# A graph attention layer: the three loop queues in another order, equal chunks, weights folded first

**Profile.** One profiled execution on the slowest core, in us unless ns is written; L12 is line 12 of the kernel. 1 busy time (PEld: TensorE's weight loads), 2 busy tenths in 40 slices (PEclk: granted clock), 3 DMA queues, 4 the chain that ended last, 5 costly groups with the idle time before them and its releaser, 6 DMA issues.

```text
span 3038.7 us, 54798 instructions
## 1 busy us (share of the span) xinstructions
PE 2493.1 (82%) x12807; PEld 1673.9 (55%) x12807; DVE 2179.7 (72%) x4912; ACT 1088.8 (36%) x3217; POOL 1642.0 (54%) x1673
## 2 busy tenths in 40 slices
PE   4877868888888888888888888888888888888875
PEld 3444435565555555555556555555556555555543
DVE  5555557777777777777777777777777777777754
ACT  1222223334333333334333433333333333343332
POOL 0000037766666665666666666666666666666552
PEclk9999978888888888888888888888888888888876
DMA  3555567766666666666666666666666666666675
GB/s 101 195 193 194 196 198 229 213 207 203 197 191 198 203 206 190 195 208 198 200 192 199 208 201 185 204 200 201 194 195 203 206 196 192 202 202 204 185 153 106
DMA packets 300607, 588.18 MB, mean 194 GB/s; under 512 B 73205, under 2 KB 182369, under 8 KB 300545
## 3 DMA queue, kind: packets, MB, share of 16 engines
q0 software_dynamic: 132000, 432.64, 49.8%
q1 hardware_dynamic: 128609, 97.58, 10.4%
q10 hardware_dynamic: 39984, 57.81, 5.4%
HBM read 486.15 MB, written 103.45 MB: 194 GB/s over the span
## 4 chain that ended last, share of the span: by engine, by line
PE 41%; issue 25%; DVE 18%; ACT 8%; DMA 5%; DVEq 1%; POOL 1%; ACTq 1%; SPq 0%; POOLq 0%
PE bank L682 14%; PE bank L657 12%; DVE prod L1160 8%; PE bank L586 3%; DMA kv<-x 3%; PE bank L699 2%; PE bank L643 2%; PE bank L627 2%; ACT scratch L890 2%; PE bank L590 2%; PE bank L700 2%; ACT onehot L857 2%; ACT tT L882 1%; DMA z_first<-sum_rows 1%; DVE ln L1269 1%
## 5 line engine op out<-in xcount | busy, mean ns | idle before, releaser
L530 POOL DMA_INDIRECT kv<-kv_rows,src_l x1650 | 1636.6, 992 | 1358.4 <-PE bank L682 527.9
L657 PE MATMUL bank<-qs,onehotT 128*128 128x256 bf16 x4923 | 777.8, 304 | 281.4 <-DVE prod L1160 281.4
L682 PE MATMUL bank<-kv,onehot 128*128 128x264 f32 x3240 | 942.8, 440 | 45.1 <-DVE kv L1252 45.0
L682 PEld LDWEIGHTS bank<-kv,onehot 128*128 128x128 f32 x3240 | 673.3, 220 | 186.0 <-issue 68.3
L657 PEld LDWEIGHTS bank<-qs,onehotT 128*128 128x128 bf16 x4923 | 477.0, 106 | 468.7 <-DVE prod L1160 307.0
L1160 DVE TENSOR_TENSOR prod<-kv,bank 128x512 f32<-128x512 f32 x872 | 561.9, 646 | 31.7 <-PE bank L657 27.7
L1242 DVE TENSOR_TENSOR kv<-kv 128x1024 f32<-128x1024 f32 (+1 forms) x432 | 497.1, 1151 | 32.3 <-DMA z_first<-sum_rows 32.3
L1167 DVE TENSOR_REDUCE score<-prod 128x32 f32<-128x1024 f32 (+1 forms) x436 | 501.8, 1151 | 3.9
L857 ACT ACTIVATE onehot<-bank 128x512 f32<-128x512 f32 (+1 forms) x432 | 242.7, 562 | 305.2 <-PE bank L627 305.2
L866 ACT ACTIVATE onehotT<-bank 128x512 bf16<-128x512 f32 (+1 forms) x440 | 237.6, 566 | 141.9 <-PE bank L643 141.9
L904 ACT ACTIVATE yy<-yy,ln 128x256 f32<-128x256 f32 x110 | 66.0, 600 | 610.5 <-DVE ln L1277 610.5
(11 more groups left out here) (191 smaller groups left out, 2223.0 us busy)
## 6 DMA issues: line engine op xcount, KB each, us to landing
kv<-kv_rows,src_l POOLq DMA_INDIRECT x1650, 4.0
kv_rows<-kv ACTq DMA_DIRECT2D x49, 512.0 KB, 2.8
qs<-q_rows SPq DMA_DIRECT2D x111, 192.0 KB
q_rows<-kv ACTq DMA_DIRECT2D x49, 384.0 KB, 2.6
sum_rows<-acc SPq DMA_DIRECT2D x108, 132.0 KB, 3.5
result<-yy SPq DMA_DIRECT2D x110, 128.0 KB
last_rows<-yy SPq DMA_DIRECT2D x110, 128.0 KB
xr<-res_rows SPq DMA_DIRECT2D x108, 128.0 KB, 3.5
```

What stands on the lines that cost most here:

```text
L530: pool.indirect_dma_start(out=kv[:, c.slot, g, 0:2 * D], out_offset=None, in_=kv_dram, in_offset=bass.IndirectOffsetOnAxis(ap=src_l[:, c.s ...
L657: last = nc.tensor.matmul(ps_q[(k.slot * NQ + q) % 3][:, (g - g0) * D:(g - g0 + 1) * D], onehotT[:, k.slot, g], qs[:, k.slot, part], start ...
L682: last = nc.tensor.matmul(ps_agg[:, 0:WC], onehot[:, g], kv[:, c.slot, g, D:D + WC], start=(g == 0), stop=(g == G - 1))
```

**Starting point.**

| what | before |
|---|---|
| time, median of 3 runs (lowest, highest) | 3043.17 us (3042.45, 3047.42) |
| the profiled execution's own time | 3040.43 us |
| its span | 3038.7 us |
| busy: TensorE, VectorE, ScalarE, GpSimd | 2493.1, 2179.7, 1088.8, 1642.0 us |
| granted TensorE clock, mean | 0.852 |
| gathers by GpSimd in the whole run | 1650 |

**Task.**

```python
k = (h @ Wk.T + bk).reshape(n, H, DK)
q = (h @ Wq.T + bq).reshape(n, H, DK)
v = (h @ Wv.T + bv).reshape(n, H, DK)
k = jnp.einsum('nhd,hde->nhe', k, rel_att)
v = jnp.einsum('nhd,hde->nhe', v, rel_msg)
score = jnp.einsum('ehd,ehd->eh', q[dst], k[src]) * rel_pri / sqrt_dk
m = jax.ops.segment_max(score, dst, num_segments=n)
ex = jnp.exp(score - m[dst])
z = jax.ops.segment_sum(ex, dst, num_segments=n)
attn = ex / z[dst]
agg = jax.ops.segment_sum(v[src] * attn[:, :, None], dst, num_segments=n)
trans = agg.reshape(n, D_OUT) @ Wa.T + ba
alpha = jax.nn.sigmoid(skip)
x = _layernorm(x + trans * alpha + h * (1.0 - alpha), axis=-1)   # h is x
```

**Change tried.** Every chunk but the last takes 1905 edges (200000 over 105, rounded up) where it took 1919 and the last one 424. The padded index arrays in HBM are rewritten as rows of 1922 words, one for each chunk, in which 15 filler and carried entries stand ahead of the edges, so that the carried slot is the 15th and last of its row (F = 14) and not the first. The main loop's instructions of TensorE, ScalarE and VectorE are put in another order; GpSimd's and SyncE's orders in the loop stay. In the setup, VectorE works out only what the offsets need and goes on to the folding; GpSimd builds the code tables and the offset tables, which ScalarE copies out of PSUM for it, and clears the state. The small bias loads move from SyncE to ScalarE's queue, and the padding and zeroing transfers behind the first two loads of x. In the projection loop VectorE makes the residual rows of the next tile ahead of the work on this one, and ScalarE's order is shifted in the same way. The diff, cut:

```diff
-    EC = C - 1
+    EC = -(-E // -(-E // (C - 1)))
     J = -(-E // EC)
+    F = C - 1 - EC
...
+    RW = C + 2
+    L = E - (J - 1) * EC + 1
...
@ sync: carry_sums
-                sp.wait_ge(gat[c.slot][0], c.landed(32))
+                sp.wait_ge(gat[c.slot][F // 2], c.landed(16 * PAIRS[F // 2][1]))
...
-                sp.dma_start(kv[0:1, c.slot, 0, D:2 * D], bass.AP(acc_dram.tensor, row, [[WC, 1], [1, D]]))\
+                sp.dma_start(kv[0:1, c.slot, F, D:2 * D], bass.AP(acc_dram.tensor, row, [[WC, 1], [1, D]]))\
...
@ gpsimd: setup
+            after(pool.tensor_tensor(wide, bc(nu[:, :], 1, G), bc(gsel[:, 0], 2, P), ALU.mult))
+            after(pool.tensor_tensor(wide, wide, bc(gsel[:, 1], 2, P), ALU.subtract))
+            after(pool.tensor_tensor(table_b[:, :, :], wide, bc(nu2[:, :], 1, G), ALU.add))
...
+            pool.wait_ge(tab_cp, 3)
+            after(pool.tensor_scalar(nb_t, iota_s, float(P), None, ALU.mult))
...
+            pool.memset(ys[:, :], -BIG).then_inc(tables, 1)
...
@ tensor: setup
-            pe.wait_ge(tables, 1)
-            pe.wait_ge(wts_in, N_WTS)
-            pe.wait_ge(fold_in, 1)
-
+            pe.wait_ge(wts_in, 16 * 4)
+            pe.wait_ge(rel_in, 16 * 2 * HPB)
+            pe.wait_ge(ident_rdy, 1)
             for k in range(4):
+                pe.wait_ge(fold_in, k + 1)
...
@ tensor: main loop
                     tails_T(c)
+                    onehot_unit(c, 0)
+                    onehot_unit(c, 1)
                     spread_q(n1, 3)
-                    onehot_unit(c, 0)
+                    carries_T(c)
                     spread_q(n1, 4)
-                    onehot_unit(c, 1)
-                    carries_T(c)
+                    onehot_unit(c, 2)
+                    onehot_unit(c, 3)
+                    codes_T(n2)
                     spread_q(n1, 5)
-                    onehot_unit(c, 2)
-                    codes_T(n2)
-                    onehot_unit(c, 3)
                     spread_q(n1, 6)
+                    onehotT_unit(n2, 0)
                     masks_T(n2)
-                    onehotT_unit(n2, 0)
+                    spread_q(n1, 7)
+                    onehotT_unit(n2, 1)
+                    finish_T(p, 3)
+                    onehotT_unit(n2, 2)
+                    spread_q(n2, 0)
+                    finish_mm(p)
                     aggregate(c, 0)
-                    finish_T(p, 3)
-                    onehotT_unit(n2, 1)
-                    spread_q(n1, 7)
+                    onehotT_unit(n2, 3)
                     aggregate(c, 1)
-                    finish_mm(p)
-                    onehotT_unit(n2, 2)
-                    onehotT_unit(n2, 3)
-                    spread_q(n2, 0)
                     aggregate(c, 2)
                     spread_q(n2, 1)
                     spread_q(n2, 2)
...
@ scalar: main loop
                     edge_codes(n2, c)
-                    copy_sums(p)
+                    statistics(c.plus(-2), c)
                     copy_onehot(c, 0)
-                    statistics(c.plus(-2), c)
+                    masks(n2, c)
                     copy_onehot(c, 1)
                     square_high(n2)
-                    masks(n2, c)
+                    copy_sums(p)
                     copy_onehot(c, 2)
-                    weights(c)
                     copy_codes(n2)
+                    link_masks(n2)
                     copy_onehot(c, 3)
-                    link_masks(n2)
                     copy_masks(n2)
                     copy_onehotT(n2, 0)
+                    weights(c)
+                    copy_onehotT(n2, 1)
+                    copy_tT(p)
+                    copy_onehotT(n2, 2)
                     layer_norm(c.plus(-2))
-                    copy_tT(p)
-                    copy_onehotT(n2, 1)
-                    copy_onehotT(n2, 2)
                     copy_onehotT(n2, 3)
...
@ vector: projection loop
+            def add_bias(t, ahead=True):
+                if ahead:
+                    residual_rows(t.next())
                 v.wait_ge(kv_mm, t.done(credit=2))
...
@ vector: weigh
-                if t == 0:
+                if t == F // 4:
                     mark["weigh"] = lapped(ins)
...
@ vector: main loop, the order before
-                    settle(c, count[0])
-                    forward(c); multiply(n1, 0); backward(c, c); multiply(n1, 1); squares(n2); sames(n2)
-                    scores(n1, 0); across(c, c); heads_a(n2); square_low(n2); multiply(n1, 2); carried(c)
-                    heads_b(n2, c); either(c); first_max(c); top(c, c); one_runs(n2); distance(c, c)
-                    multiply(n1, 3); scores(n1, 1); norm_a(p); weigh(c, 0); norm_b(c); first_weight(c, c)
-                    norm_c(p, c); weigh(c, 1); multiply(n1, 4); rstd_step(old, c, 0); multiply(n1, 5)
-                    rstd_step(old, c, 1); scores(n1, 2); rstd_step(old, c, 2); weigh(c, 2)
-                    rstd_step(old, c, 3); multiply(n1, 6); rstd_step(old, c, 4); multiply(n1, 7)
-                    residual(p); scores(n1, 3); weigh(c, 3)
@ and after (each multiply also gets the arguments c, seam)
+                    seam = count[0]
+                    sames(n2); multiply(n1, 0); forward(c, seam); multiply(n1, 1); backward(c, c); squares(n2)
+                    scores(n1, 0); rstd_step(old, c, 0); across(c, c); multiply(n1, 2); multiply(n1, 3)
+                    heads_a(n2); rstd_step(old, c, 1); square_low(n2); carried(c); norm_a(p)
+                    rstd_step(old, c, 2); one_runs(n2); either(c); norm_b(c); multiply(n1, 4)
+                    multiply(n1, 5); top(c, c); norm_c(p, c); distance(c, c); scores(n1, 1); weigh(c, 0)
+                    multiply(n1, 6); weigh(c, 1); heads_b(n2, c); weigh(c, 2); weigh(c, 3)
+                    rstd_step(old, c, 3); multiply(n1, 7); rstd_step(old, c, 4); scores(n1, 2)
+                    scores(n1, 3); residual(p); first_max(c); first_weight(c, c)
...
```

More of the change, by code:

```diff
@@ L226, in gnn_program @@
         wts_in = sem("wts_in")
+        rel_in = sem("rel_in")
+        bias_in = sem("bias_in")
+        ident_rdy = sem("ident_rdy")
+        tab_cp = sem("tab_cp")
+        cnt_rdy = sem("cnt_rdy")
         knots_in = sem("knots_in")
@@ L365, in _ @@
                     sp.dma_start(rfold[DK * q:DK * q + DK, k, :, DK * q:DK * q + DK],
[L366 to L382, removed]
+                                 rm.rearrange("(a q) d e -> q d a e", q=HPB)[q]).then_inc(rel_in, 16)
             def load_tile(t, base):
@@ L392, in _ @@
             load_tile(Tile2(0, 1), STEP)
+            for pad, arr in ((dst_pad, dst), (src_pad, src)):
+                sp.dma_start(bass.AP(pad.tensor, RW + F + 1, [[RW, J - 2], [1, EC + 2]]),
+                             bass.AP(arr.tensor, EC - 1, [[EC, J - 2], [1, EC + 2]])).then_inc(pads_in, 16)
+                sp.dma_start(bass.AP(pad.tensor, F + 2, [[RW, 1], [1, EC + 1]]),
+                             bass.AP(arr.tensor, 0, [[EC, 1], [1, EC + 1]])).then_inc(pads_in, 16)
+                sp.dma_start(bass.AP(pad.tensor, (J - 1) * RW + F + 1, [[RW, 1], [1, L]]),
+                             bass.AP(arr.tensor, (J - 1) * EC - 1, [[EC, 1], [1, L]])).then_inc(pads_in, 16)
+            sp.wait_ge(pad_tile, 2)
+            for k, pad in enumerate((dst_pad, src_pad)):
+                sp.dma_start(bass.AP(pad.tensor, 0, [[RW, 1], [1, F + 2]]), padi[0:1, k * T:k * T + F + 2])\
+                    .then_inc(pads_in, 16)
+                sp.dma_start(bass.AP(pad.tensor, RW, [[RW, J - 1], [1, F + 1]]), padi[0:J - 1, k * T:k * T + F + 1])\
+                    .then_inc(pads_in, 16)
+                sp.dma_start(bass.AP(pad.tensor, EP - TAIL, [[T, 16], [1, T]]), padi[0:16, k * T:(k + 1) * T])\
+                    .then_inc(pads_in, 16)
+            sp.wait_ge(zero_rdy, 1)
+            sp.dma_start(rows1(res_dram, N * D), zero_rows).then_inc(zeros_in, 16)
+            for k in range(2):
+                sp.dma_start(bass.AP(q_dram.tensor, N * QW + k * (QW // 2), [[QW, P], [1, QW // 2]]),
+                             zero_rows[:, 0:QW // 4].bitcast(BF16)).then_inc(zeros_in, 16)
             with sp.Fori(0, PL - 1) as i:
@@ L405, in load_chunk @@
             def load_chunk(c, s):
-                first = sp.value_load(base_i[0:1, bass.ds(s, 1)], min_val=0, max_val=EP - C - 2)
+                first = sp.value_load(base_i[0:1, bass.ds(s, 1)], min_val=0, max_val=EP - RW)
                 second = sp.snap(first + 1)
@@ L510, in _ @@
                                base=0, pattern=[[1, P]], channel_multiplier=-1).then_inc(consts, 1)
-            pool.memset(codes[:, :], 1.0).then_inc(consts, 1)
+            after(pool.memset(ident[:, :], 0.0))
+            pool.affine_select(out=ident[:, :], in_=ident[:, :], compare_op=ALU.not_equal, fill=1.0,
+                               base=0, pattern=[[-1, P]], channel_multiplier=1).then_inc(ident_rdy, 1)
+            pool.memset(zero_rows, 0.0).then_inc(zero_rdy, 1)
```

(144 more changed lines are left out.)

214 lines of the change are left out of this document (79 added, 135 removed).

**Predicted.** No engine is full; three in-order queues waiting for each other bound the chunk loop. Loop minus 354 us, folding about minus 20, projection minus 30, together minus 404 us: 2640 us, range 2500 to 2810.

**After the run.** New time over old: 0.8494, so faster.

| what | before | after |
|---|---|---|
| time, median of 4 runs (lowest, highest) | 3044.74 us (3042.45, 3047.42) | 2585.74 us (2573.01, 2600.11) |
| ratio, 95% interval | | 0.8494 (0.8446 to 0.8541) |
| span of the profiled execution | 3038.7 us | 2597.6 us |
| gathers | 1650 | 1605 |
| granted TensorE clock, mean | 0.852 | 0.916 |

The kernel became 459 us faster. The profiled execution is the longest of the four after, so the spans differ by 441 us only.

What follows compares the result with a forecast made beforehand.

Steps and rivals of the forecast that it cites:

- VectorE's stand of 3.08 us for ScalarE's square and of 1.89 us for the output product: Chunk loop: the new order takes both VectorE waits off, leaving 18.5 us of VectorE work a chunk.
- the carried row's late slot: Chunk loop: the carried row, now slot 14, is needed only at the last weighing, far behind its transfers; no separate size.
- the floor: Chunk loop: 15 gathers at 1.25 us on GpSimd make a chunk at least 18.8 us.
- the sum: Whole kernel: loop minus 354 us, earlier folding about 20 us, residual one tile ahead 30 us; together minus 404 us.
- the allowance for meshing: Chunk loop: three queues near 19 us rarely mesh, so a chunk was taken as 20.8 us.
- the turn that went: Chunk loop: equal chunks probably remove one turn of three, 35 turns for 36, 105 chunks priced against 108 at 23.5 us.
- folding the weights ahead of the tables: Ahead of the loop: folding starts at 40 us behind the tables; folding first saves about 20 us.
- making the residual rows one tile ahead in the projection: Projection ahead of the loop: x is freed earlier, 24 times about 1.2 us, or 30 us saved.
- The clock: TensorE throughout the loop: granted 0.85; one that stands less may be granted more, with no size given.

**Why the prediction was right.**

**What made the kernel faster.** The order of the three loop queues did most of it: with the old orders put back alone the kernel took 2869.9 us against 2585.7, so 284 of the 459 us are theirs, and a chunk took 23.4 us against 20.7. The equal chunks with the carried slot last are the next: with the old chunks put back alone it took 2670.0 us, 84 us more. The stages ahead of the loop gave 63 us by the traces; that was not run by itself. The three make 431 us; the other 28 us are not assigned, and the run with the old orders was timed once.

**The waits in the loop.** The prediction said that VectorE's stand of 3.08 us for ScalarE's square and of 1.89 us for the output product would go. Both are gone after, and both are back, at 3.1 and 2.0 us, with the old orders. That the one wait was worth its length is not so: with only the square and the masks moved ahead of the statistics in the kernel before, the wait fell by 2.1 us a chunk, the chunk by 0.7 us, and the kernel to 2966.8 us from the 3047.8 us of the kernel before beside it. VectorE's and TensorE's wait for the carried row came out from behind it. The old order had such waits side by side, and the new one takes them together. The prediction also counted on the carried row's late slot. The chunk did not need it: with the old chunks put back, and with them the carried slot first in its row, a chunk took 20.3 us up to the last three. Part of the shorter chunk may be owed to the higher clock (below); no run separates it.

**The chunk: 20.8 us forecast, 20.7 us measured, for another reason.** The prediction put the floor at 15 gathers of 1.25 us, 18.8 us, and added 2 us because three queues near 19 us rarely mesh. They mesh: GpSimd issues without a pause, and half of the chain that ended last is its gathers. The 1.9 us are in the gathers themselves. One that begins while VectorE weighs values, both operands in SBUF, ends 0.82 us behind that weighing, so four weighings a chunk raise the mean gather from 0.95 to 1.08 us. With the weighing's second operand in PSUM, and the order of the queues as it was, the mean fell to 0.95 us, a chunk to 18.9 us and the kernel to 2407.6 us. That the step failed did not show in the sum, because the allowance for meshing happened to have the size of the cost that was not seen: there the number came out by luck. Rows of the kernel before could have shown it: its gathers took 0.99 us on average and 0.95 us undisturbed, though there GpSimd had 209 us in 1000 to spare.

The Trainium skill, "SBUF — State Buffer", section "Who interferes with whom", says that a VectorE instruction with two SBUF inputs contends with a GpSimd instruction that reads SBUF. The runs agree: a gather, which reads its row numbers in SBUF, waited for the weighing with two SBUF operands, and not for the one with a single SBUF operand (1.08 against 0.95 us).

**The turns.** 1605 gathers are 107 chunks, 35 turns and two ahead, as forecast. The prediction priced the turn that went at three ordinary chunks, 3 x 23.5 = 70 us. It was worth more, because the three stood at the end of the run: in the kernel before they took 31.3, 31.1 and 33.7 us, 96 us together, and from the last chunk's first gather to the end it was 56.6 us where it is now 42.2. With the old chunks put back alone the three took 97.5 us, although the other chunks took 20.3 us. VectorE waited there up to 15.7 us for the carried row, whose store took 8 to 9 us where it otherwise took about 4; why the transfers were slower there is not shown. Against this, the shorter chunk gave a little less than forecast: 267.5 us over the first 106 chunks by the traces, where the sum had 105 x 2.7 = 284. The loop and its end gave 378 us where 354 were forecast.

**Ahead of the loop.** The two terms, minus 20 us for folding the weights ahead of the tables and minus 30 us for making the residual rows one tile ahead in the projection, came to minus 50 and measured minus 63, each wrong. Folding did start 27 us earlier (12.7 against 40.1 us), but the third tile of x came 11 us later, 74.9 against 64.0 us: the padded index arrays are copied as 103 rows, and the two issues held SyncE's queue, which also loads x, for 8.2 and 29.1 us. Before, the arrays were copied as 16 rows, and the two issues took 0.65 and 0.57 us. Cut into 96 and 7 rows they took 1.5 and 1.4 us, the third tile came at 32.8 us, and the kernel took 2536.3 us. The prediction had taken these copies, moved behind the first loads and cut into other rows, for free. The projection gained more than said: from the third tile to the first gather it takes 283.7 us where it took 357.7, that is 74 us or 1.6 us a tile, where the sum had 30; the transfers of x are 3% of the chain that ended last before and under 0.5% after.

The Trainium skill, "DMA: Bandwidth & Descriptors", section "Why a DMA increments its semaphore by 16 and not by 1", says that a transfer goes out on the largest number of engines, at most 16, that divides the slowest dimension of both its sides: by that rule one for 103 rows and 16 for 96. The traces agree: while the 103 rows went out, from 18 to 50 us, the packets of SyncE's queue took 6.4% of the time of 16 engines, and with 96 and 7 rows, from 9 to 18 us, 80.4%.

**The clock.** The prediction left it open. From 1000 to 2000 us the granted clock is 0.85 before and 0.92 after, means between the two levels of 1.2 and 2.4 GHz, and TensorE's sums take 399 ns a matmul where they took 439. With the old orders it is 0.85, with the weighing from PSUM 0.97. TensorE's busy time alone does not put the runs in this order: with only the square and the masks moved ahead, the clock was 0.90 although TensorE was busy 836 us of the 1000, less than the 853 us before.

**What to carry to other kernels.**

When several engines wait for each other in turn, one wait is not worth its length: moving two operations ahead in one queue shortened the chunk by a third of the wait that it removed, and the whole order gave the rest. A floor taken from an engine's undisturbed instruction holds only if nothing else slows that instruction down, so look at the longest ones and at what runs beside them before saying what the next limit is. Work that falls away is priced by the rows of the place where it stood: the three chunks at the end of the run took 31 to 34 us and not the loop's 23.5. A transfer's row count is part of its price: 103 rows held a queue for 29 us where 96 and 7 held it for 1.4 us, so look at the count above all on a queue that something waits behind.

**What the runs showed of the hardware that was not expected.**

- An indirect gather on GpSimd takes 0.95 us, and when it begins well within a VectorE multiplication of two SBUF operands it ends 0.82 us after that has ended. Where three such multiplications stood back to back, 43 of 104 gathers that began in the first ended only behind the third and took 3.55 us. With one operand in PSUM the gathers take 0.95 us on average, and the kernel gains 178 us.
- A copy of 103 rows of 1907 words held the issuing queue for 8.2 us, and the next like it for 29.1 us; as 96 and 7 rows, 1.5 and 1.4 us. While the 103 rows went out, the queue's packets took 6.4% of the time of the 16 transfer engines, as much as one of them, and with 96 and 7 rows 80.4%.
